# Spreading slot numbers over partitions with 16-bit products in the second edge pass of a graph kernel

### What does this kernel compute?

```python
q = linear(x, wq, bq)
k = linear(x, wk, bk)
v = linear(x, wv, bv)
src, dst = (edge_index[0], edge_index[1])
scores = jnp.sum(q[dst] * k[src], axis=-1) * scale
scores = scores + (edge_weight[:, None] @ we + be)[:, 0]
seg_max = jax.ops.segment_max(scores, dst, num_segments=n)
exp_s = jnp.exp(scores - seg_max[dst])
denom = jax.ops.segment_sum(exp_s, dst, num_segments=n)
attn = exp_s / jnp.maximum(denom[dst], 1e-12)
message = v[src] * attn[:, None]
out = jax.ops.segment_sum(message, dst, num_segments=n)
```

### Which lines change?

A copy of the slot numbers and of the identity matrix is kept in bfloat16. Spreading the columns is a matrix product of the two with a 32-bit result, in place of a 32-bit transposition. The slot numbers are small whole numbers, which bfloat16 holds exactly. The 32-bit slot numbers stay, since another product reads them.

```diff
+        slot16 = sb("slot16", [P, 3, B], BF16)
+        ident16 = sb("ident16", [P, P], BF16)
...
             def turn_slots(quad, m, kb, q):
                 for i in range(4):
-                    last = tr(psT[0][:, i * P:(i + 1) * P],
-                              slotb[:, kb, q * 4 + i:q * 4 + i + 1].to_broadcast([P, P]), ident[:, :])
+                    last = mm(psT[0][:, i * P:(i + 1) * P],
+                              slot16[:, kb, q * 4 + i:q * 4 + i + 1].to_broadcast([P, P]), ident16[:, :],
+                              start=True, stop=True)
                 last.then_inc(row_ps, 1)
...
                     if s == 10 and not (last and cc == RING - 6):
+                        nc.vector.tensor_copy(slot16[:, (kb + 1) % 3, :], slot_c[:, bass.ds(c + 6, B)])
                         nc.vector.tensor_copy(slotb[:, (kb + 1) % 3, :],
                                               slot_c[:, bass.ds(c + 6, B)]).then_inc(slotb_ok, 1)
...
             v.wait_ge(lk_ps, 3)
+            link(nc.vector.tensor_copy(ident16[:, :], ident[:, :]))
+            nc.vector.tensor_copy(slot16[:, 0, :], slot_c[:, 0:B])
             nc.vector.tensor_copy(slotb[:, 0, :], slot_c[:, 0:B]).then_inc(slotb_ok, 1)
```

### What does the profiler show before the change?

The page is one execution under the profiler, slowest core; times in us unless marked ns, Lnnn a source line. Parts: engine busy times, 40 slices in busy tenths (PEclk is TensorE's granted clock), DMA queues, the critical chain, the costliest instruction groups (busy, mean ns, idle before and its releaser), DMA issues. The chain is left out here.

```text
span 6757.3 us, 108892 instructions
## 1 busy us (share of the span) xinstructions
PE 5323.5 (79%) x22641; PEld 4070.1 (60%) x22641; DVE 3188.9 (47%) x10797; ACT 2693.6 (40%) x7088; POOL 3672.7 (54%) x4192
## 2 busy tenths in 40 slices
PE   3476767656666669756999999998986699999999
PEld 2244444434444458634777777666665588888888
DVE  8822222211111134545777777666665344444443
ACT  3333333332223222102555555555554244444443
POOL 2377777777777723235777777777774111111110
PEclk6588888888888879858999999999998899999999
DMA  6444444455555533254555555555554211111110
GB/s 141 142 124 125 125 125 124 125 134 138 137 138 137 135 91 106 84 170 139 148 148 147 146 146 146 139 138 139 139 139 84 90 31 30 30 29 30 30 30 6
DMA packets 489465, 744.78 MB, mean 110 GB/s; under 512 B 117334, under 2 KB 372046, under 8 KB 488105
## 3 DMA queue, kind: packets, MB, share of 16 engines
q0 software_dynamic: 171232, 467.42, 25.8%
q1 hardware_dynamic: 317770, 273.29, 16.5%
HBM read 593.23 MB, written 147.19 MB: 110 GB/s over the span
## 5 line engine op out<-in xcount | busy, mean ns | idle before, releaser
L1220 PE MATMUL psB<-reg 128*128 128x257 f32 x4896 | 1544.6, 409 | 363.0 <-DMA reg<-t_hs,sidx 305.2
L1029 POOL DMA_INDIRECT reg<-t_xn,sidx x1632 | 1547.3, 948 | 515.2 <-issue 469.7
L1029 POOL DMA_INDIRECT reg<-t_hs,sidx x1632 | 1550.6, 950 | 502.9 <-issue 477.9
L1220 PEld LDWEIGHTS psB<-reg 128*128 128x128 f32 x4896 | 893.6, 199 | 658.3 <-issue 315.9
L1479 PE MATMUL psA<-reg,fold 128*128 128x257 f32 x3264 | 1008.5, 390 | 137.5 <-DVE nb L2534 129.0
L2201 DVE TENSOR_TENSOR reg<-psT,slot_c 128x1024 f32<-128x1024 f32 x204 | 249.8, 1225 | 1584.4 <-PE psB L1220 1584.0
L2534 DVE SCALAR_TENSOR_TENSOR nb<-psA,reg 128x257 f32<-128x257 f32 x1632 | 665.6, 421 | 498.1 <-DMA reg<-t_xn,sidx 274.8
L1933 ACT COPY reg<-psB 128x257 f32<-128x257 f32 x1630 | 605.6, 372 | 737.3 <-PE psB L1220 714.6
L1220 PE MATMUL psA<-reg 128*128 128x257 f32 x1632 | 556.9, 458 | 401.4 <-DMA reg<-t_hs,sidx 385.2
L1479 PEld LDWEIGHTS psA<-reg,fold 128*128 128x128 f32 x3264 | 592.9, 190 | 327.4 <-DVE nb L2534 224.2
L990 POOL TENSOR_TENSOR nb<-nb,half 128x1 f32<-128x1 f32 x300 | 163.9, 564 | 1061.8 <-DVE nb L2066 1040.6
(11 more groups left out here) (440 smaller groups left out, 6689.2 us busy)
## 6 DMA issues: line engine op xcount, KB each, us to landing
t_sum<-reg SPq DMA_DIRECT2D x408, 128.5 KB
reg<-t_qk SPq DMA_DIRECT2D x1632, 16.1 KB
reg<-t_hs,sidx POOLq DMA_INDIRECT x1632
reg<-t_xn,sidx POOLq DMA_INDIRECT x1632
nb<-in_x SPq DMA_DIRECT2D x100, 128.0 KB, 2.2
nb<-t_xnT SPq DMA_DIRECT2D x100, 128.0 KB
nb<-t_xn2T SPq DMA_DIRECT2D x100, 128.0 KB, 3.7
t_sum<-zrow SPq DMA_DIRECT2D x5, 1285.0 KB
```

Of the source, the lines that this page charges most:

```text
L1029: nc.gpsimd.indirect_dma_start(out=GR[:, slot, 0:D], out_offset=None, in_=table_[:, :], in_offset=bass.IndirectOffsetOnAxis(ap=sidx[:, h, ...
L1220: return mm(psums[:, 0:D1], SEL[:, s, :], GR[:, ring_slot, :], start=True, stop=True)
```

### What were the times without the change?

| | |
|---|---|
| median of 3 runs | 6760.32 us (6754.8 to 6762.92) |
| the profiled execution | 6759.98 us, its span 6757.3 us |
| busy share of the span | TensorE (PE) 79%, VectorE (DVE) 47%, ScalarE (ACT) 40%, GpSimd (POOL) 54% |
| first edge pass | about 330 to 2,380 us |
| second edge pass | about 3,100 to 5,190 us |
| a typical 200 us of the second pass (4300 to 4500) | PE busy 180.27, DVE 130.19, ACT 110.85, POOL 151.23; granted TensorE clock 1.00 |

### What did the forecast say?

The prediction took GpSimd's gather cadence of 1.25 us to bound the second edge pass. It set 0 to -7 us from steadier index copies against 0 to +3 us from added copies, giving 6758 us, range 6748 to 6767 us.

### What happened to the run time?

New time over old: 1.0065, so slower.

The changed kernel takes 6805.41 us, the kernel before 6760.32 us, both medians of five; the ratio is 1.0065 with a 95% interval of 1.0051 to 1.0078, so the change makes it slower by 0.5 to 0.8%. One execution of the five, at 7899 us with a granted clock of 0.649, is disturbed and stays out of the ratio; the other four lie between 6801.47 and 6809.57 us. The profiled execution took 6809.57 us, with a span of 6807.3 us.

The account below looks back on a forecast made before the run.

Parts of the forecast that it names:

- GpSimd's cadence of one gather in 1.25 us sets the pace of the pass: Second edge pass: GpSimd's gathers, 948 ns each plus 0.30 us, account for 2039 us of 2051.4 us.
- At most 12 us can be won by freeing the gathers of every wait: Second edge pass: everything other engines do to hold up GpSimd's gathers was put at about 12 us at most.
- The shorter products bring nothing, as TensorE is off the chain: Second pass: shortening TensorE's transpositions, 210.5 us in 1,768 us, comes free beside GpSimd's fixed cadence.
- The added copies cost 0 to 3 us: Second pass, VectorE: one copy per 16 chunks, about 200 ns, 102 times, adds 0 to +3 us.
- the thinner TensorE work lets its granted clock fall: Second pass: clock falls from 1.0 towards 0.8, late index copies cost some 20 us, 6780 us; over 0.2% slower: 0.03.

### Why was the prediction wrong?

It forecast 6758 us and no change, in a range of 6748 to 6767 us; the time was 6805.41 us, 0.65% slower.

**The main cause.** The change made the kernel 45 us slower because it put eight VectorE instructions ahead of the loop that runs the first half of the second edge pass, and so moved this loop in VectorE's code to a place where each of its turns begins with a longer stop of VectorE. Eight memsets of an unused tile at that place, with the kernel before otherwise untouched, gave 6806.91 us where the kernel before gave 6757.43 us on that chip. With four memsets more in the changed kernel it took 6749.7 us. VectorE's stop at the loop's turn went from 3.2 us, with a second of 1.4 us after ten instructions, to 5.4 us in which only two instructions got through. TensorE then stood idle 4.2 to 4.8 us instead of about 2.1 us, its granted clock went to half for 6.8 us, and VectorE came late with the indices on which GpSimd's gathers wait: 3.2 us for each of 13 turns, 42 us, of the 44.0 us by which the span from first to last gather grew.

**GpSimd's cadence of one gather in 1.25 us sets the pace of the pass: right as the fastest pace, not as the pace that the change left.** A gather takes 947 to 948 ns, with 0.30 us before the next, in the two kernels and all four variants, and where VectorE no longer stops, 48 gathers take 60 us. In the first half of the changed kernel's pass VectorE and TensorE set the pace: 64.89 us for 48 gathers.

**At most 12 us can be won by freeing the gathers of every wait: it fits.** The kernel before with twelve idle instructions wins 9.4 us of it, at 2042.0 us from first to last gather against 2051.4 us, and the launch took 6749.0 us.

**The shorter products bring nothing, as TensorE is off the chain: right only where the stops are gone.** Two kernels have the loop at the same place: the changed one with four memsets more took 6749.7 us, and the kernel before with twelve took 6749.0 us. Where the stops are long TensorE is on the chain: with VectorE's code of the change kept and the 32-bit transpositions put back, first to last gather took 2104.2 us, and with the 16-bit products 2095.4 us. So they save about 9 us there, by one trace of each. Four transpositions took 0.44 us of the timeline (3967.27 to 3967.71) and four 16-bit products 0.23 us (3943.26 to 3943.49).

**The added copies cost 0 to 3 us: the step that failed.** The copies' own work was sized rightly, at 0.17 us each, and costs nothing, as the 6749.7 and 6749.0 us show. But the sum counted new instructions only by the time they take. The term that it put at nothing is where they push the code behind them, and in its place the span of the gathers grew by 44.0 us. The trace of the kernel before holds the stops, if not what moving them would cost: VectorE is idle for about 3.0 to 3.6 us at thirteen places some 61 us apart, each time with "issue" as the releaser, and the gathers took 9.4 us longer than with twelve idle instructions put in, where the stops are gone.

**The way to slower that was named, "the thinner TensorE work lets its granted clock fall": its signs came, its cause did not.** The clock did fall, to 0.95 over the first half of the pass, and the index copies did delay the issuer. But with the 32-bit transpositions put back and VectorE's code kept, the kernel still took 6809.53 us at 0.96. With the eight memsets and no thinner work it fell to 0.96 too, and with twelve it stayed at 1.00. So the clock falls with TensorE's idle time at the turns; the thinner work alone, with the long stops gone, left it at 1.00.

**What stays open.** How the 3.2 us of a turn divide between the stop and the half clock is not settled. The stops alone grew by less: 2.9 + 2.2 us at one turn of the changed kernel, against 3.2 + 1.4 us on average before, is 0.5 us. But before, two score products went out between the stops, and TensorE stood idle 2.4 us less. Turns of one kernel, with the same stops, give a price for the clock. In the kernel with the eight memsets eight turns with 3.4 us at half clock took 65.2 us and five with 6.8 us took 66.3 us; with the old transpositions put back into the changed kernel it was 65.2 and 66.4 us; and in the kernel before two turns with 3.4 us took 63.0 us and eleven at full clock 61.4 us. So 3.4 us at half clock went with 1.1 to 1.6 us of turn. By that, as an estimate, the 6.8 us in every turn of the changed kernel are 2.2 to 3.2 us of its turn. No run kept the stop and took the clock away.

From 3300 to 4060 us, inside the first loop, in the kernel before, in the changed one, and in the changed one with four memsets more the line of this queue reads (packets, MB, share of the DMA engines):

```profile
q14 instruction: 159, 1.30, 0.5%
q14 instruction: 149, 1.22, 0.5%
q14 instruction: 99, 0.81, 0.3%
```

That is 13 packets a turn where VectorE stops at the branch, as also with the eight memsets (148) and with the old transpositions put back (147), and 8 where it does not, as also with the twelve memsets (100). In the second loop, where it never stops, all of these kernels fetch 7 a turn. So when the loop moved by four instructions, five packets of code a turn went with the stops.

The Trainium skill, "Runtime: NRT & Kernel Launch", section "Instruction fetch mechanics", says that an engine's instructions are refilled in blocks of 256, that two blocks are held, and that "a taken branch whose target isn't in the current 2-page window forces a DMA fetch". The runs agree as far as they reach. VectorE's turn of the first loop is 282 records in the trace before and 285 after, with 48 accumulator reads besides. By that figure of the Trainium skill, as an estimate, a loop of this length that begins a few instructions ahead of a block's edge would touch three blocks, and one that begins just behind it two; moving it by four took the stop at the branch from 2.9 to 0.3 us. The second loop, 223 and 226 records and 48 accumulator reads, never stopped for more than 0.33 us at its branch. The size of a block is not shown by any run here.

### What carries over to other kernels?

A change that adds an instruction ahead of or in a loop moves all the code behind it on that engine, and where a loop turns with a stop of several us, this can outweigh everything else in the change, in either direction: here eight instructions cost 49 us and twelve won 8 us. So look for idle time of one engine with "issue" as its releaser that comes once per turn, before sizing anything else. Compare two versions only at the same place: pad both with a few idle instructions, and see whether the difference stays.

### What did the runs show of the hardware?

Of the same kernel, with 0, 8 and 12 idle instructions ahead of the second pass, the times were 6757.43, 6806.91 and 6749.0 us. Twelve are faster than none, and eight are slower by 0.7%.

TensorE's clock stayed full through an idle stretch of about 2.1 us at 11 of 13 turns of the kernel before, and stood at half for 6.8 us behind one of 4.2 to 4.8 us at every turn of the kernel after. A stop of one engine is so paid for twice, once as itself and once in the slower clock of another.

The traces list 13 instruction packets a turn where VectorE stopped for 2.8 to 3.4 us at the loop's branch, and 8 a turn in the same loop moved by four instructions, where it stopped for 0.3 us.
